# Group sums of the ternary quantisation: 16 bf16 TensorE matmuls replaced by a VectorE reduction and one f32 matmul

## The diff under test

The 16 slices of a unit's absolute values are added up by one VectorE reduction over a strided view, into an f32 tile of [128, 256] (`gsr`, a single buffer). TensorE then adds the four partitions with one f32 matmul, with the block matrix now f32. In TensorE's order the group sum of unit m+1 moves behind the first third of unit m; on VectorE the reduction stands ahead of unit m's gating or evictions and the quantisation behind their first third. To make room, `hsq` has one buffer instead of two, in both FFNs.

```diff
-    blk4 = (p[:, None] // 4 == p[None, :] // 4).astype(BF)
+    blk4 = (p[:, None] // 4 == p[None, :] // 4).astype(np.float32)
...
-    hsq = sb("hsq", RG + 4 * KB, [128, 2, 512], BF16)
+    hsq = sb("hsq", RG + 4 * KB, [128, 512], BF16)
+    gsr = sb("gsr", RG + 5 * KB, [128, 256], F32)
...
         def gsum(u):
-            te.wait_ge(a_abs, 2 * u + 2)
+            te.wait_ge(v_gsr, u + 1)
             if u >= 2:
                 te.wait_ge(v_s, u - 1)
-            for i in range(16):
-                li = te.matmul(bank(6 + u % 2)[:, 0:256], blk4[:, :], a2[u % 2][:, i, :],
-                               start=(i == 0), stop=(i == 15))
-            li.then_inc(p_gs, 1)
+            te.matmul(bank(6 + u % 2)[:, 0:256], blk4[:, :], gsr[:, :],
+                      start=True, stop=True).then_inc(p_gs, 1)
...
         for u in range(3, NQU):
-            if u + 1 < NQU:
-                gsum(u + 1)
-            if is_gu(u):
-                for t in range(3):
+            if u == 88:
+                rms_sum(0)
+                rms_sum(1)
+            for t in range(3):
+                if u == 88 and t == 2:
+                    rms_sum(2)
+                if is_gu(u):
                     gate_up(u, t, False)
-            else:
-                if u == 88:
-                    rms_sum(0)
-                    rms_sum(1)
-                for t in range(3):
-                    if u == 88 and t == 2:
-                        rms_sum(2)
+                else:
                     for a in range(2):
                         proj(u, t, a)
+                if t == 0 and u + 1 < NQU:
+                    gsum(u + 1)
...
+        def group_part(u):
+            ve.wait_ge(a_abs, 2 * u + 2)
+            if u >= 1:
+                ve.wait_ge(p_gs, u)
+            ve.tensor_reduce(gsr[:, :], a2[u % 2][:, :, :].rearrange("p i c -> p c i"),
+                             axis=mybir.AxisListType.X, op=ALU.add).then_inc(v_gsr, 1)
...
+            if g >= 1:
+                ve.wait_ge(v_acc, g)
+            ve.tensor_tensor(hsq[:, :], h, h, op=ALU.mult).then_inc(v_hsq, 1)
             ve.wait_ge(v_hsq, g + 1)
             if u == 0:
-                ve.tensor_copy(ssq[:, t, :], hsq[:, g % 2, :]).then_inc(v_acc, 1)
-            else:
-                ve.tensor_tensor(ssq[:, t, :], ssq[:, t, :], hsq[:, g % 2, :], op=ALU.add).then_inc(v_acc, 1)
+                ve.tensor_copy(ssq[:, t, :], hsq[:, :]).then_inc(v_acc, 1)
+            else:
+                ve.tensor_tensor(ssq[:, t, :], ssq[:, t, :], hsq[:, :], op=ALU.add).then_inc(v_acc, 1)
...
         variance(0, 7, lnr[:, 0, :])
+        group_part(0)
         quant(0)
         ve.wait_ge(a_ln, 2)
         for hf in range(2):
             apply_ln(hf, xst[hf], lambda r, hf=hf: xn[:, 0, 8 * hf + r, :], lnm[:, 0, :], lnr[:, 0, :])
         cast_x(2)
         cast_x(3)
+        group_part(1)
         quant(1)
         variance(1, 5, lnr[:, 1, :])
+        group_part(2)
         quant(2)
...
         for m in range(3, NQU):
             if m + 1 < NQU:
-                quant(m + 1)
-            if is_gu(m):
-                for t in range(3):
+                group_part(m + 1)
+            for t in range(3):
+                if is_gu(m):
                     gated(m, t)
-            else:
-                for t in range(3):
+                else:
                     for a in range(2):
                         evict(m, t, a)
+                if t == 0 and m + 1 < NQU:
+                    quant(m + 1)
```

More of the change, by code:

```diff
@@ L109, in build_program @@
     rope_d = dram("rope", [128, 2, TLOC], F32, "ExternalInput")
-    blk4_d = dram("blk4", [128, 128], BF16, "ExternalInput")
+    blk4_d = dram("blk4", [128, 128], F32, "ExternalInput")
     tri_d = dram("tri", [128, 256], BF16, "ExternalInput")
@@ L179, in build_program @@
     cst = RG + 13 * KB
[L180 to L186, removed]
+    blk4 = sb("blk4s", cst, [128, 128], F32)
+    tri = sb("tris", cst + 512, [128, 256], BF16)
+    onesf = sb("onesfs", cst + 1024, [128, 128], F32)
+    idn = sb("idns", cst + 1536, [128, 128], BF16)
+    onesb = sb("onesbs", cst + 1792, [128, 128], BF16)
+    vones = sb("voness", cst + 2048, [128, 48], BF16)
+    flag = sb("flags", cst + 2144, [128, 1], F32)
     pp = [nc.alloc_psum_tensor(f"pp{k}", [128, 1024], F32) for k in range(4)]
@@ L250, in build_program @@
     v_xn = sem("v_xn")
+    v_gsr = sem("v_gsr")
     v_s = sem("v_s")
@@ L1058, in gated @@
             ve.wait_ge(v_ev, e + 1)
-            ve.tensor_tensor(hsq[:, g % 2, :], h, h, op=ALU.mult).then_inc(v_hsq, 1)
+            if g >= 1:
+                ve.wait_ge(v_acc, g)
+            ve.tensor_tensor(hsq[:, :], h, h, op=ALU.mult).then_inc(v_hsq, 1)
             ve.wait_ge(v_hsq, g + 1)
             if u == 0:
-                ve.tensor_copy(ssq[:, t, :], hsq[:, g % 2, :]).then_inc(v_acc, 1)
+                ve.tensor_copy(ssq[:, t, :], hsq[:, :]).then_inc(v_acc, 1)
             else:
-                ve.tensor_tensor(ssq[:, t, :], ssq[:, t, :], hsq[:, g % 2, :], op=ALU.add).then_inc(v_acc, 1)
+                ve.tensor_tensor(ssq[:, t, :], ssq[:, t, :], hsq[:, :], op=ALU.add).then_inc(v_acc, 1)
         def evict(u, t, a):
@@ L1124, in vector_program @@
             if t == 1:
+                group_part(3)
                 quant(3)
@@ L1274, in vector_program @@
             ve.wait_ge(v_f2, k + 1)
-            ve.tensor_tensor(hsq[:, k % 2, :], hh, hh, op=ALU.mult).then_inc(v_hsq2, 1)
+            if k >= 1:
+                ve.wait_ge(v_acc2, k)
+            ve.tensor_tensor(hsq[:, :], hh, hh, op=ALU.mult).then_inc(v_hsq2, 1)
             ve.wait_ge(v_hsq2, k + 1)
             if v == 0:
-                ve.tensor_copy(ssq[:, t, :], hsq[:, k % 2, :]).then_inc(v_acc2, 1)
+                ve.tensor_copy(ssq[:, t, :], hsq[:, :]).then_inc(v_acc2, 1)
             else:
-                ve.tensor_tensor(ssq[:, t, :], ssq[:, t, :], hsq[:, k % 2, :], op=ALU.add).then_inc(v_acc2, 1)
+                ve.tensor_tensor(ssq[:, t, :], ssq[:, t, :], hsq[:, :], op=ALU.add).then_inc(v_acc2, 1)
         ve.wait_ge(a_ln, 19 + 2)
```

## What the kernel has to compute

```python
def ternary_quant(w_fp32, g=64):
    w = w_fp32.astype(jnp.bfloat16)
    w_g = w.reshape(-1, g)
    scale = jnp.clip(jnp.mean(jnp.abs(w_g), axis=-1, keepdims=True), 1e-08, None)
    q = jnp.clip(jnp.round(w_g / scale), -1, 1)
    w_hat = (q * scale).reshape(w.shape)
    return w + jax.lax.stop_gradient(w_hat - w)

def ffn(x, w_gate_up, w_proj):                      # D = 2048, H = 8192
    gu = jnp.einsum('bsd,hd->bsh', x, ternary_quant(w_gate_up))
    gate, up = jnp.split(gu, 2, axis=-1)
    hn = rms_norm(silu(gate) * up)
    return jnp.einsum('bsh,dh->bsd', hn, ternary_quant(w_proj))

x = x + 0.5 * ffn(layernorm(x), ...)
x = x + attention(layernorm(x), wq, wk, wv, wo)     # not touched by the change
x = x + 0.5 * ffn(layernorm(x), ...)                # same weights, read quantised from a cache
```

## The kernel as it stood

| | before |
|---|---|
| median of 3 runs | 4262.08 us (4260.77 to 4903.99) |
| the profiled execution: its own time, its span | 4263.53 us, 4262.0 us |
| TensorE busy | 3977.6 us (93%) |
| VectorE busy | 1984.4 us (47%) |
| ScalarE busy | 1161.9 us (27%) |
| GpSimd busy | 405.8 us (10%) |
| chain that ended last | PE 84%, DVE 7%, issue 6% |
| group-sum matmuls (L508) | 1536, 185.0 us busy, mean 274 ns |

### Profiler output for the unedited kernel

The page is one execution under the profiler, slowest core; times in us unless marked ns, Lnnn a source line. Parts: engine busy times, 40 slices in busy tenths (PEclk is TensorE's granted clock), DMA queues, the critical chain, the costliest instruction groups (busy, mean ns, idle before and its releaser), DMA issues.

```text
span 4262.0 us, 51219 instructions; the slowest of 8 cores (4251.0 to 4262.0 us)
## 1 busy us (share of the span) xinstructions
PE 3977.6 (93%) x19646; PEld 1901.8 (45%) x19646; DVE 1984.4 (47%) x2694; ACT 1161.9 (27%) x1049; POOL 405.8 (10%) x273
## 2 busy tenths in 40 slices
PE   4799999999999999999988688886999999999999
PEld 1344444444444444444433344432444444444444
DVE  5655555555455554555599766515222222221111
ACT  4334423444334343234432146511000000000000
POOL 2100000000000000000066521173000000000000
PEclk8899999999999999999999899897999999999999
DMA  6144564436854468444578631260222222123332
GB/s 219 60 149 147 168 219 148 144 129 207 296 167 129 144 192 297 166 146 148 176 234 265 208 119 60 78 229 30 80 79 71 78 79 78 71 99 111 117 108 70
DMA packets 94510, 609.10 MB, mean 143 GB/s; under 512 B 9920, under 2 KB 10176, under 8 KB 30656
## 3 DMA queue, kind: packets, MB, share of 16 engines
q1 hardware_dynamic: 94272, 605.83, 42.7%
HBM read 438.02 MB, written 167.77 MB: 142 GB/s over the span
## 4 chain that ended last, share of the span: by engine, by line
PE 84%; DVE 7%; issue 6%; POOL 2%; ACT 1%; DMA 1%; DVEq 0%; SPq 0%; POOLq 0%; ACTq 0%
PE pp L532 31%; PE pp L755 20%; PE pp L543 12%; PE pp L782 10%; PE pp L508 4%; PE pp L646 3%; PE pp L721 1%; DVE part L1087 1%; POOL sxx L1388 1%; DVE qT L1192 1%; DVE xn L1027 1%; DVE part L1081 1%; DVE rtB L1189 1%; DVE rtA L1187 1%; DVE a L1039 0%
## 5 line engine op out<-in xcount | busy, mean ns | idle before, releaser
L532 PE MATMUL pp<-xn,wh 128*128 128x512 bf16 x6048 | 1320.9, 380 | 16.3 <-DVE wh L1049 16.3
L532 PEld LDWEIGHTS pp<-xn,wh 128*128 128x128 bf16 x6048 | 592.8, 98 | 720.6 <-issue 23.4
L755 PE MATMUL pp<-xn,wh 128*128 128x512 bf16 x4032 | 870.7, 379 | 0.0
L543 PE MATMUL pp<-hbuf,wh 128*128 128x512 bf16 x3072 | 682.3, 384 | 37.1 <-DVE part L1081 37.1
L755 PEld LDWEIGHTS pp<-xn,wh 128*128 128x128 bf16 x4032 | 394.6, 98 | 476.1 <-issue 0.8
L543 PEld LDWEIGHTS pp<-hbuf,wh 128*128 128x128 bf16 x3072 | 303.3, 99 | 405.1 <-issue 58.8
L829 ACT ACTIVATE a<-raw 128x2048 bf16<-128x2048 f32 x192 | 365.0, 1901 | 322.6 <-DVE wh L1049 322.6
L1057 DVE TENSOR_TENSOR hbuf<-gb,pp 128x512 bf16<-128x512 bf16 x192 | 131.5, 685 | 589.0 <-ACT gb L849 589.0
L835 ACT ACTIVATE wh<-raw 128x2048 bf16<-128x2048 f32 x192 | 364.7, 1900 | 6.3 <-PE pp L527 6.3
L849 ACT ACTIVATE gb<-pp 128x512 bf16<-128x512 f32 x192 | 114.4, 597 | 886.1 <-PE pp L532 882.3
L982 ACT ACTIVATE gb<-pp 128x512 bf16<-128x512 f32 x128 | 76.5, 598 | 800.0 <-PE pp L755 793.7
(11 more groups left out here) (135 smaller groups left out, 2728.2 us busy)
## 6 DMA issues: line engine op xcount, KB each, us to landing
raw<-wgu SPq DMA_DIRECT2D x128, 1024.0 KB, 8.0
cache<-wh SPq DMA_DIRECT2D x96, 1024.0 KB, 10.4
wh<-cache SPq DMA_DIRECT2D x96, 1024.0 KB, 4.8
part<-part SPq DMA_DIRECT2D x48, 1536.0 KB, 8.6
raw<-wp SPq DMA_DIRECT2D x64, 1024.0 KB, 8.2
raw<-wat SPq DMA_DIRECT2D x40, 1024.0 KB, 8.1
xst<-x_feat SPq DMA_DIRECT2D x6, 2048.0 KB, 15.5
xres<-x_feat SPq DMA_DIRECT2D x8, 1536.0 KB, 10.2
```

What stands on the lines that cost most here:

```text
L532: li = te.matmul(bank(b + a), w[:, i, 128 * a:128 * a + 128], xn[:, t, i, :], start=(i == 0), stop=(i == 15))
L543: li = te.matmul(bank(b), wh[u % 4][:, i, 128 * a:128 * a + 128], hbuf[:, i, t, :], start=(i == 0), stop=(i == 15))
L755: li = te.matmul(bank(b + a), wh[v % 4][:, i, 128 * a:128 * a + 128], xn3[:, i, 512 * t:512 * t + 512], start=(i == 0), stop=(i == 15))
```

## Expected

TensorE's queue was taken to bound the streamed units, VectorE the last eight. Savings of 63 us, less about 30 us there and 3 us at the start, gave 30 us net: 4232 us, range 4195 to 4300 us.

## On the chip

Slower: a run takes 6.5% more time than it did.

| | before | after |
|---|---|---|
| profiled execution, its time | 4263.53 us | 4539.25 us |
| ratio to before, 95% interval | | 1.0652 (1.0629 to 1.0674) |
| median of 5 runs | 4262.08 us | 4855.39 us |
| TensorE busy | 3977.6 us (93%) | 3958.2 us (87%) |
| VectorE busy | 1984.4 us (47%) | 2636.0 us (58%) |

The kernel became 6.5% slower. The median of the runs after lies above the profiled execution because in three of the five runs one half of the chip ran at a lower clock; the ratio leaves those out.

The account below looks back on a forecast made before the run.

Parts of the forecast that it names:

- The price of the reduction: VectorE's reduction over 4096 elements: 157 ns fixed and about 1.04 ns per element, estimated at 4.4 us.
- the strongest way to a slower kernel: VectorE reads the 512-byte stride at half rate: 8.8 us per reduction, about 4510 us; slower by over 2% given 0.17.
- the terms of that sum: Half-rate case: 4.4 us more on TensorE's path in 57 units, 30 us more in the last stage.
- The wait in a gate/up unit: Reduction ends near 7.45 us, TensorE's first 32 matmuls at 6.9 us; a 0.6 us wait leaves about 0.6 of 1.2 us.
- Projection units: 24 projection units of the first three chunks save 29 us, less 5 us where the group sum covered a gating wait.
- The saving in TensorE's queue: Sixteen group-sum matmuls of 1.75 us become one f32 matmul of 0.55 us, saving 1.2 us if VectorE's sum is ready.
- The last eight units and the start: VectorE bounds the last eight units, where seven reductions add about 30 us; the start loses 3 us.
- the three terms: 63 us saved in the streamed units, about 30 us added in the last eight units, 3 us lost at the start.

## Afterwards

### Why the prediction was wrong

The forecast was 4232 us, a gain of 30 us; the kernel took 4539.25 us in its profiled execution, 1.0652 of before. The main cause is the length of VectorE's reduction: 7.13 us, because it reads elements that stand 512 bytes apart. TensorE, which bounds the kernel, then waits for it in nearly every unit. With as many elements read from neighbouring places (the sums are then those of other weights, the work is the same) it took 4.41 us and the kernel 4254.85 us (two cores ran for some 145 us at a granted clock of 0.81; the other six were done by 4230.2 us); with the slow reduction left as it is but issued one third of a unit earlier (some 4.5 us by the trace) the kernel took 4223.49 us, faster than before (0.9887).

- **The price of the reduction is the step that failed.** I put 4.4 us on it, from a fixed 157 ns and 1.04 ns per element. Those figures come from operations on neighbouring elements, and for these they are right: 4.41 us measured, whether for 256 sums of 16 or 64 sums of 64. The step of 512 bytes adds 2.7 us to 4096 elements, 0.66 ns each, about 1.70 ns per element in all. I had named a slower strided read as the strongest way to a slower kernel, with 8.8 us and 4510 us. The way was the right one, and the range of 4195 to 4300 us closed against it; that 4510 lies near the measured 4539 is luck. At the measured 7.13 us the terms of that sum (2.7 us more in 57 gate/up units and in the seven reductions of the last units) give about 4405 us, an estimate; the waits of the projection units and the clock, which it left out, and waits that cost more than their length make up the rest. The Trainium skill, in "SBUF — State Buffer" under the swizzle of the DMA ports, says that SBUF is read in lines of 16 bytes and that accesses which change the line each time pay for it; it gives no figure for VectorE. The two runs agree in direction, 7.13 against 4.41 us; no run has a step between 2 and 512 bytes, so that the lines of 16 bytes are the reason is not shown. The Trainium skill, in "VectorE: DVE Perf Modes", table of performance tiers, says that `tensor_reduce` has the slowest mode only; the 1.04 ns per neighbouring element agree with that.
- **The wait in a gate/up unit: mechanism right, size wrong.** The reduction does start where the gating ends, and TensorE does finish its 32 matmuls first. With 4.41 us TensorE waits 0.62 us, where I had forecast 0.6; with 7.13 us it waits 3.3 us.
- **Projection units: no wait forecast, 1.2 us measured.** This too follows from the length of the reduction, which is longer than the 6.9 us of TensorE's first 32 matmuls. So their whole gain of 1.2 us was lost (22.6 us a unit against 22.47). With the short reduction they gained it (21.2 us).
- **A second cost on the wait, not forecast: the clock.** Behind many of the waits of 3.3 us TensorE ran 3.5 to 5 us at a granted clock of 0.50 to 0.52 (1.2 GHz). Matmuls that only filled the wait kept the clock at 1.00 and brought 71.5 us back in units 4 to 88.
- **The saving in TensorE's queue: right, a little larger.** Sixteen matmuls took 1.75 us and I put 0.55 us on the f32 matmul. Without a wait 84 units took 1780.9 instead of 1887.2 us, 1.27 us saved in each, which puts the f32 matmul near 0.5 us.
- **The last eight units and the start: right places, low prices.** In the last eight units VectorE is the bound, and each reduction adds to it: a unit went from 29.8 to 35.4 us, and with neighbouring elements to 32.4 us. The stretch lost 43.7 us where 30 were forecast; with neighbouring elements it lost 25.0 us. All that lies outside the stream and this stretch lost 12.9 us where 3 were forecast for the start; with 64 sums of neighbouring elements it lost 3.5 us.

With the reduction at the price that I had put on it the whole forecast comes out. The kernel with 64 sums of 64 neighbouring elements gained 59.2 us in units 4 to 88 and lost 25.1 us in the last units and 3.5 us elsewhere: its span is 4231.5 us, 30.5 us less than before. The forecast was 63 less 30 less 3 us, 4232 us. That the errors of the three terms cancel to 0.5 us is luck, but none of them is above 5 us. So what failed is that one price, with the clock as a further cost of the waits that it brought.

The account closes so in units 4 to 88: -106.3 us for the work taken off TensorE, +228.5 us of waits for the reduction (84 waits in the list of waits), +71.5 us of clock, and 25.4 us left over (219.1 in all). Most of this is how a wait is counted: from the modelled end of the matmul before it, although without a wait the f32 matmul overlaps that end. From one f32 matmul to the next a gate/up unit with a wait of 3.33 us and a full clock takes 24.72 us, one without a wait 21.15 us, so a wait costs about 0.24 us more than its length, an estimate of 20 us over 84 waits. About 5 us stay open. With +43.7 and +12.9 us outside it makes the 275.7 us between the two spans.

### What to carry to other kernels

When work moves from the engine that bounds a kernel to an idle one, what counts is not the added load but whether the result is there when the bounding engine asks for it. Here the same 7.2 us of VectorE work cost 6.5% in one place of its program order and gained 1.1% in another, one third of a unit earlier. Price a strided read by a strided row; where the trace has none, let the range include a slower rate. And a stall of the bounding engine can cost more than its own length: here the clock behind it added 71.5 us to 228.5 us of waits.

### What the runs showed of the hardware

- A VectorE reduction of 128x4096 bf16 to f32 takes 4.41 us with neighbouring elements, for 256 sums as for 64, and 7.13 us with a step of 512 bytes. Other steps were not measured.
- In the changed kernel the clock fell behind some waits of 3.3 us and not behind others: units of 24.7 us stand between units of 26.4 and 27.5 us with the same wait ahead of them. Behind waits of 0.6 us nearly all gate/up units kept to 22.0 us. What decides which wait of 3.3 us brings the clock down is not shown.
- The granted clock also stood at 0.81 for some 145 us on two cores of one run, with TensorE busy throughout; why is not shown.
